# Cross-attention scores as products over 32 rows in four row groups, with queries masked by head parity

### What is the reference?

```python
q = _nan_clean(proj(hs, Wq, bq, S))
k = _nan_clean(proj(at, Wk, bk, T))
v = _nan_clean(proj(at, Wv, bv, T))
scale = max(math.sqrt(HD), 1e-08)
scores = jnp.einsum('bhsd,bhtd->bhst', q, k) / scale
scores = jnp.clip(scores, -50.0, 50.0)
...
attend = (attention_mask.astype(jnp.float32) > 0.5)[:, None, None, :]
scores = jnp.where(attend, scores, -10000.0)
scores = jnp.clip(scores, -50.0, 50.0)
probs = jax.nn.softmax(scores, axis=-1)
...
ctx = jnp.einsum('bhst,bhtd->bhsd', probs, v)
```

### Which lines change?

The order of the heads in the rows of the cross-attention query and key weights and biases is changed on the host, so that each group of 32 rows of a chunk holds two heads that belong to one bank of four. The query eviction now writes two versions of each chunk, one with the even heads' rows and one with the odd heads' rows set to zero. A scores product reads 32 rows of keys and 256 columns of queries (even version, then odd version), at its own row group of the array; eight products fill four banks, S0, S1, T1 and QB, and are all issued before the router's products.

```diff
@@ -157,8 +160,7 @@
         x1 = sb("x1", [P, D])
         x1b = sb("x1b", [P, D])
         x1T = sb("x1T", [P, KC, P])
-        qT = sb("qT", [P, KC, P])
-        q_blk = sb("q_blk", [P, HC, KC, P])
+        q_par = sb("q_par", [P, KC, 2, P])
         ex = sb("ex", [P, H, P])
 
...
@@ -299,6 +302,8 @@
             return (av_pr[:, PH * n:PH * n + PH],
                     p_self[:, PH * n:PH * n + PH].unsqueeze(2).to_broadcast([P, PH, HD, H]),
                     v_dt[:].unsqueeze(1).to_broadcast([P, PH, HD, H]))
+
+        s_banks = (S0, S1, T1, QB)
 
         block = es.enter_context(nc.Block())
@@ -408,24 +413,31 @@
                         ins = nc.tensor.matmul(G[:, 0:D], hidT[:, e], wd_sb[:, e], start=(e == 0), stop=(e == E - 1))
                     ins.then_inc(y_done, 1)
 
-                def scores(g):
+                def scores():
                     if tB is None:
                         return
-                    if g == 0:
-                        pe.wait_ge(kT_out, tB + 1)
-                        if tC is None:
-                            pe.wait_ge(r1_done, tB + 1)
-                        else:
-                            pe.wait_ge(hidT_out[1], tC + 1)
-                    elif g == 1 and tD is not None:
+                    pe.wait_ge(kT_out, tB + 1)
+                    pe.wait_ge(q_out, tB + 1)
+                    if tC is None:
+                        pe.wait_ge(r1_done, tB + 1)
+                    else:
+                        pe.wait_ge(hidT_out[0], tC + 1)
+                        pe.wait_ge(hidT_out[1], tC + 1)
+                        pe.wait_ge(hid_done[1], tC + 1)
+                    if tD is not None:
                         pe.wait_ge(r2_done, tD + 1)
-                    elif g >= 2:
-                        pe.wait_ge(exp_done[g - 2], tB + 1)
-                    c, h0 = g * GH // HC, g * GH % HC
-                    if c == 0:
-                        pe.wait_ge(q_spread, HC * tB + h0 + GH)
-                    nc.tensor.matmul((S0, S1)[g % 2][:], kT[:, c], q_blk[:, h0:h0 + GH, c, :],
-                                     start=True, stop=True).then_inc(scores_done[g], 1)
+                    if tP is not None:
+                        pe.wait_ge(v_out, tP + 1)
+                    elif tQ is not None:
+                        pe.wait_ge(v_out, tQ + 1)
+                    for c in range(KC):
+                        for g in range(SG):
+                            ins = nc.tensor.matmul(s_banks[g][:, 2 * P * c:2 * P * c + 2 * P],
+                                                   kT[RG * g:RG * g + RG, c],
+                                                   q_par[RG * g:RG * g + RG, c].rearrange("p e s -> p (e s)"),
+                                                   start=True, stop=True, tile_position=(RG * g, 0))
+                            if c == KC - 1:
+                                ins.then_inc(scores_done[g], 1)
 
                 def values(g):
                     if tB is None:
@@ -458,7 +470,7 @@
                 if tB is not None:
                     pe.wait_ge(attnT_out, tB + 1)
                     if after(tB, 1):
-                        pe.wait_ge(exp_done[2], tB)
+                        pe.wait_ge(exp_done[0], tB)
                     for c in range(KC):
                         ins = nc.tensor.matmul(S0[:, 0:D], attnT[:, c], wo_sb[:, c], start=(c == 0),
@@ -535,16 +547,13 @@
                     for c in range(KC):
                         ins = nc.tensor.transpose(T0[:, P * c:P * c + P], x2[:, P * c:P * c + P], ident[:])
                     ins.then_inc(x2T_done, 1)
-                scores(0)
-                scores(1)
+                scores()
                 if tD is not None:
                     pe.wait_ge(x2T_hid, tD + 1)
                     pe.wait_ge(x2T_lod, tD + 1)
                     for c in range(KC):
                         ins = split_matmul(T0[:, 0:E], x2T_hi[:, c], x2T_lo[:, c], rt_hi[:, c], rt_lo[:, c], c)
                     ins.then_inc(router_done, 1)
-                scores(2)
-                scores(3)
                 values(0)
                 values(1)
@@ -620,16 +629,8 @@
                     act.wait_ge(scores_done[g], tB + 1)
                     if after(tB, 1):
                         act.wait_ge(av_done, tB)
-                    nc.scalar.activation(flat(ex[:, GH * g:GH * g + GH]), (S0, S1)[g % 2][:], ACT.Exp,
+                    nc.scalar.activation(flat(ex[:, GH * g:GH * g + GH]), s_banks[g][:], ACT.Exp,
                                          scale=SCALE).then_inc(exp_done[g], 1)
-
-                def spread(h):
-                    if tB is None:
-                        return
-                    act.wait_ge(q_out, tB + 1)
-                    if after(tB, 1):
-                        act.wait_ge(scores_done[SG - 1], tB)
-                    nc.scalar.activation(q_blk[:, h], qT[:], ACT.Identity, scale=h_mask[:, h:h + 1]).then_inc(q_spread, 1)
 
                 if tD is not None:
                     act.wait_ge(av_done, tD + 1)
@@ -696,29 +697,24 @@
                 if tB is not None:
                     act.wait_ge(q_done, tB + 1)
                     if after(tB, 1):
-                        act.wait_ge(q_spread, HC * tB)
-                    for c in range(KC):
-                        ins = nc.scalar.activation(qT[:, c], T1[:, P * c:P * c + P], ACT.Identity,
-                                                   bias=bq_sb[:, c:c + 1])
+                        for g in range(SG):
+                            act.wait_ge(scores_done[g], tB)
+                    for c in range(KC):
+                        for e in range(2):
+                            ins = nc.scalar.activation(q_par[:, c, e], T1[:, P * c:P * c + P], ACT.Identity,
+                                                       bias=bq_par[:, e, c:c + 1], scale=par_mask[:, e:e + 1])
                     ins.then_inc(q_out, 1)
-                spread(0)
-                spread(1)
-                spread(2)
                 hidden_t(0)
                 hidden_t(1)
-                spread(3)
                 if tB is not None:
                     act.wait_ge(v2_done, tB + 1)
                     if after(tB, 1):
-                        act.wait_ge(scores_done[SG - 1], tB)
                         act.wait_ge(av_done, tB)
                     for c in range(KC):
                         ins = nc.scalar.activation(kT[:, c], U[:, P * c:P * c + P], ACT.Identity,
                                                    bias=bk_sb[:, c:c + 1])
                     ins.then_inc(kT_out, 1)
                     copy(v2[:, :, 0:HD], U[:, D:2 * D].rearrange("p (h d) -> p h d", d=HD)).then_inc(v2_out, 1)
-                spread(4)
-                spread(5)
                 if tD is not None:
                     act.wait_ge(pow2, tD + 1)
                     nc.scalar.activation(nmr2[:], nm2[:], ACT.Identity, scale=rstd2[:]).then_inc(nmr2_done, 1)
@@ -728,8 +724,6 @@
                     if tC is not None:
                         act.wait_ge(x2c_done, tC + 1)
                     nc.scalar.activation(x2[:], r2[:], ACT.Identity, bias=nmr2[:], scale=rstd2[:]).then_inc(x2_done, 1)
-                spread(6)
-                spread(7)
                 if tD is not None:
                     act.wait_ge(x2T_done, tD + 1)
...
@@ -1145,6 +1140,12 @@
             nc.vector.tensor_scalar(rs2[:], rs[:], rs[:], None, ALU.mult).then_inc(c_dve, 1)
             nc.vector.tensor_scalar(gam_rs[:], gam_sb[:], rs[:], None, ALU.mult).then_inc(c_gam, 1)
             dve.wait_ge(l_cross, 16 * 4)
+            dve.wait_ge(c_mask, 1)
+            nc.vector.tensor_reduce(par_mask[:], h_mask[:].rearrange("p (a e) -> p e a", e=2), AX, ALU.add
+                                    ).then_inc(c_par, 1)
+            dve.wait_ge(c_par, 1)
+            nc.vector.tensor_tensor(bq_par[:], bq_sb[:].unsqueeze(1).to_broadcast([P, 2, KC]),
+                                    par_mask[:].unsqueeze(2).to_broadcast([P, 2, KC]), ALU.mult).then_inc(c_bqp, 1)
             nc.vector.tensor_copy(bv_wide[:], bv_sb[:].unsqueeze(2).to_broadcast([P, KC, P])).then_inc(c_bvw, 1)
             nc.vector.tensor_scalar(att[:], mask_sb[:], 0.5, EX_HI, ALU.is_gt, ALU.mult).then_inc(c_att, 1)
@@ -1193,6 +1194,14 @@
         rscale=L0_xattn_residual_scale, router=L0_ffn_router_w, gate=L0_ffn_gate_proj, up=L0_ffn_up_proj,
         down=L0_ffn_down_proj).items()}
 
+    order = [GH * g + 2 * c + e for c in range(KC) for g in range(SG) for e in range(2)]
+
+    def by_group(w):
+
+        return w.reshape(H, HD, -1)[order].reshape(H * HD, -1)
+
+    a["wq2"], a["wk2"] = by_group(a["wq2"]), by_group(a["wk2"])
+    a["bq"], a["bk"] = by_group(a["bq"]), by_group(a["bk"])
     gu = np.stack([a["gate"], a["up"]]).reshape(2, 2, EH, KC, P, F).transpose(4, 3, 1, 0, 2, 5)
     laid = {
         "x": a["x"], "xT": transposed(a["x"]), "ctxT": transposed(a["ctx"]), "mask": a["mask"].T,
```

(9 more changed lines are left out.)

### What did one profiled run look like?

One profiled execution on the slowest core, in us unless ns is written; L12 is line 12 of the kernel. 1 busy time (PEld: TensorE's weight loads), 2 busy tenths in 40 slices (PEclk: granted clock), 3 DMA queues, 4 the chain that ended last, 5 costly groups with the idle time before them and its releaser, 6 DMA issues. The chain is left out here.

```text
span 532.7 us, 8951 instructions
## 1 busy us (share of the span) xinstructions
PE 422.3 (79%) x2372; PEld 313.2 (59%) x2372; DVE 468.6 (88%) x1018; ACT 304.2 (57%) x776; POOL 374.3 (70%) x336
## 2 busy tenths in 40 slices
PE   3332836998998989897889989698978898989985
PEld 2221515575766758474757667484747575758673
DVE  3999997899899999999999999999999999775462
ACT  3122624475574748575656748485756657667653
POOL 2885977959596968969596969789695969271010
PEclk9665769799798979899999989998999989999999
DMA  6610101010010001000000000010100000010000
GB/s 198 245 41 1 31 1 30 2 30 12 1 31 10 30 10 30 10 30 10 8 31 0 30 10 30 10 30 10 30 10 7 23 1 22 11 30 2 11 10 10
DMA packets 11827, 14.27 MB, mean 27 GB/s; under 512 B 2080, under 2 KB 10656, under 8 KB 11552
## 3 DMA queue, kind: packets, MB, share of 16 engines
q1 hardware_dynamic: 11808, 14.05, 8.3%
HBM read 11.95 MB, written 2.10 MB: 26 GB/s over the span
## 5 line engine op out<-in xcount | busy, mean ns | idle before, releaser
L816 POOL TENSOR_TENSOR qk_pr<-qk 128x512 f32<-128x512 f32 x119 | 158.9, 1361 | 12.5 <-ACT qk L585 12.5
L826 POOL TENSOR_TENSOR av_pr<-p_self,v_dt 128x512 f32<-128x512 f32 x122 | 160.5, 1333 | 0.0
L901 DVE TENSOR_REDUCE s_self<-qk_pr 128x32 f32<-128x512 f32 x128 | 85.0, 672 | 6.5 <-POOL qk_pr L816 3.2
L916 DVE TENSOR_REDUCE av_self<-av_pr 128x32 f32<-128x512 f32 x128 | 84.6, 673 | 1.4 <-POOL av_pr L826 1.2
L942 DVE TENSOR_SCALAR ex<-ex,ex_top 128x512 f32<-128x512 f32 x64 | 64.4, 1024 | 3.1 <-ACT ex L623 3.1
L841 POOL TENSOR_TENSOR rstd<-ve,neg_half 128x1 f32<-128x1 f32 x16 | 8.8, 551 | 82.9 <-DVE nm L1008 82.9
L427 PE MATMUL S<-q_blk,kT 128*128 128x512 f32 x128 | 64.2, 626 | 0.0
L408 PE MATMUL G<-wd_sb,hidT 128*128 128x256 f32 x256 | 58.2, 380 | 0.7 <-ACT hidT L585 0.7
L632 ACT ACTIVATE q_blk<-qT,h_mask 128x256 f32<-128x256 f32 x128 | 57.9, 506 | 0.5
L437 PE MATMUL U<-ex,v 128*17 128x128 f32 x512 | 24.5, 289 | 39.2 <-DVE ex L942 39.2
L408 PEld LDWEIGHTS G<-wd_sb,hidT 128*128 128x128 f32 x256 | 47.4, 190 | 7.3 <-ACT hidT L585 1.5
(11 more groups left out here) (170 smaller groups left out, 1172.9 us busy)
## 6 DMA issues: line engine op xcount, KB each, us to landing
xT_in<-xT_dram SPq DMA_DIRECT2D x16, 128.0 KB, 2.2
x_in<-x_dram SPq DMA_DIRECT2D x16, 128.0 KB, 2.3
ctxT_in<-ctxT_dram SPq DMA_DIRECT2D x16, 128.0 KB, 2.0
wgu_in<-wgu_dram SPq DMA_DIRECT2D x1, 2048.0 KB, 7.4
out_dram<-o_sb SPq DMA_DIRECT2D x16, 128.0 KB, 1.7
wd_sb<-wd_dram SPq DMA_DIRECT2D x1, 1024.0 KB, 9.4
wqkv_in<-wqkv_dram SPq DMA_DIRECT2D x2, 384.0 KB, 3.4
wo_sb<-wo_dram SPq DMA_DIRECT2D x2, 256.0 KB, 3.8
```

Source lines behind the costliest of these rows:

```text
L816: nc.gpsimd.tensor_tensor(*qk_factors(n), ALU.mult).then_inc(qk_prod, step_count(tQ, n, QK_HELP))
L826: nc.gpsimd.tensor_tensor(*av_factors(n), ALU.mult).then_inc(av_prod, step_count(tA, n, AV_HELP))
L901: nc.vector.tensor_reduce(s_self[:, PH * n:PH * n + PH], qk_pr[:, PH * n:PH * n + PH], AX, ALU.add).then_inc(qk_summed, 1)
L916: nc.vector.tensor_reduce(av_self[:, PH * n:PH * n + PH], av_pr[:, PH * n:PH * n + PH], AX, ALU.add).then_inc(av_summed, 1)
```

### How long did it take before?

| | |
|---|---|
| time, median of 3 (lowest to highest) | 535.16 us (533.18 to 535.4) |
| the profiled execution's own span | 532.7 us |
| TensorE busy, instructions | 422.3 us, 2372 |
| VectorE busy | 468.6 us, 1018 |
| ScalarE busy | 304.2 us, 776 |
| GpSimd busy | 374.3 us, 336 |

### Did it help?

Slower: a run takes 4.7% more time than it did.

| | before | after |
|---|---|---|
| time, median | 535.13 us (533.18 to 535.40, 4 runs) | 559.78 us (558.82 to 561.43, 4 runs) |
| ratio, 95% interval | | 1.0474 (1.0449 to 1.0499) |
| span of the profiled execution | 532.7 us | 558.0 us |

The kernel became 4.7% slower, while ScalarE lost 41 us of work (304.2 to 263.2) and TensorE 16 us (422.3 to 406.5). These are groups of the page after: values, clips, scores, and the query evictions in place of the spreads of the earlier trace rows.

What follows compares the result with a forecast made beforehand. The prediction took the vector engine to set the pace, busy 28.50 of a 29.85 us tile. Late clips, +8.4 us, and gains at both ends, -4 us, summed to +4.4 on 535.16: 539.5 us, range 528 to 552.

Steps and rivals of the forecast that it cites:

- The pace and the relief: Steady tile: the vector engine sets the pace; 57.9 us of spreads leave a scalar engine with over 11 us to spare.
- The row groups: Scores products: eight in four row groups run together, taking a quarter of 3.8 us a tile, about 0.95 us.
- The cause of the loss: Start of scores: all now stand behind the copy of v out of QB, ending at 331.55; before, they started at 330.20.
- 0.7 us for each of 12 tiles: Full tiles: late clips, from direct delay and missed gaps partly won back, add 0.7 us each, +8.4 us in all.
- The direct delay: First clip of a tile: starts near 333.1 instead of 332.67 because the scores wait, 0.4 us lost.
- The clips that meet GpSimd: Later clips falling under GpSimd's products: a missed gap costs up to 1.3 us, part won back where VectorE waits anyway.
- Both ends: -4 us: Start and end of the run, vector engine not full: shorter scores and missing spreads gain about 1 us in four tiles.

### Why was the prediction wrong?

It forecast 539.5 us in a range of 528 to 552, slower with a chance of 0.53. The direction came out; the size, 559.8 us, lies outside. The main cause of the loss is one wait, for ScalarE's copy of v out of the PSUM bank QB, ahead of all scores products: in the old kernel this wait alone cost 22 of the 25 us. The sum missed it in two terms by about the same amount: for nine steady tiles (between two stores of output) it had 6.3 us and 16.6 were measured, and for all the rest 2.1 - 4 = -1.9 us (three more tiles, and the gain at both ends), where +8.7 were measured.

**The pace and the relief.** It said that VectorE sets the pace and that the spreads come off an engine with time to spare. That held. With the scores no longer held up, by copying v out of QB earlier or by issuing only the products into QB, the fourth bank, late, a steady tile (the mean time from one store of output to the next, over the nine) took 29.30 and 29.34 us against 29.35 before. Eight spreads less and scores in 1.14 us buy nothing there.

**The row groups.** It took the eight products in four row groups to run together, in a quarter of 3.8 us, 0.95 us; the traces show 1.14 us. Right within 0.2 us.

**The cause of the loss.** It said that the scores would now stand behind ScalarE's copy of v out of QB and start late. That is the main cause: the old kernel with this one wait added took 557.3 us, 22 us over 535.1, and the new kernel with the wait kept from the first three banks took 537.5 us, 22 us under 559.8.

**The step that failed: 0.7 us for each of 12 tiles.** Measured were 1.84 us in each of nine steady tiles (31.19 against 29.35). Two parts were mis-sized or missing:

- The direct delay was put at 0.4 us. Measured were 0.9 us: before the change the first clip began 1.12 us after the copy of v ended, after it 2.01 us, and VectorE idled 0.94 us ahead of it. The estimate had 1.55 us in place of 2.01. It left out the 0.14 us from the copy's end to the first scores product, had 0.95 us for the products, which took 1.14, and 0.6 from the exponential's start to the clip, which took 0.74. With TensorE's idle time filled by useless products in the new and in the old kernel, so that the clock stood at 1.00 in both, these late clips cost 0.92 us a tile (30.14 against 29.22 us).
- The second price wasn't in the sum. TensorE, idle for 1.33 us before the scores and 1.48 us behind the router's products, fell to a granted clock of 0.50 from about 349.6 to 359.8 us, and the passes of the expert products behind the values took 0.63 us each instead of 0.40. The output projection behind them came late and VectorE waited for it, 8.1 us in nine tiles. With the idle time filled by useless products (the identity against a weight tile, the result never read) the clock stood at 1.00, VectorE no longer waited for that projection, a tile took 30.14 us and the kernel 547.9 us: of 1.84 us a tile, 1.05 go this way. But the lower clock alone isn't the price. Without the wait on the first three banks the same passes took 0.63 us in every steady tile too, the granted clock there was 0.87 against 0.85, and filling gained only 0.14 us a tile (29.34 to 29.20); in the kernel before it gained 0.13. By these runs the lower clock is dear only where the values are late as well and the output projection then sets the pace. The Trainium skill, "TensorE: Matmul & The Clock Gate", section "What's actually happening", puts it as "the default state is throttled, and activity releases the throttle". The trace agrees: 1.00 at 348.2 to 349.2 us, 0.50 from about 349.6 us in the idle stretch, 0.97 from 359.8 us behind steady products.

**The clips that meet GpSimd.** It feared up to 1.3 us a tile for missed gaps, part of it won back. The clips did grow, from 64.4 to 80.8 us in all, as all four of a tile now fell under GpSimd's products, where the last two did before. But later operations of VectorE no longer met them: the normalized attention, the sum of the two expert choices and the router's weights fell from 10.3, 14.8 and 11.5 us to 6.9, 3.3 and 3.6. That is 16.4 us more against 22.8 less, so by the trace the meetings moved and did not add; no run isolated this. The Trainium skill, "GPSIMD Engine Reference", section "1. Specifications", has GpSimd share its SBUF interfaces with VectorE, with contention where VectorE's instruction is in a 2-port mode or has two SBUF inputs. The trace shows a slowdown for some forms only: clips took 0.48 us alone and up to 1.37 us beside GpSimd, while the sums over 512 elements kept 0.67 us in both kernels; which condition the clips meet, no run here shows.

**Both ends: -4 us.** This term failed too. Shorter scores and missing spreads were to gain about 1 us for each of four tiles there; instead the kernel lost 5.6 us ahead of the nine steady tiles and 3.1 behind. The wait explains most of it: put alone into the old kernel, it cost 4.4 us ahead and 2.0 behind. With the fourth bank late the front was even with before or better (158.22 us against 159.69 at the store that opens the nine tiles), but the end, from the store that closes them, still took 113.0 us against 108.9. In that trace six expert passes behind the values took 2.7 and 2.4 us, where before the same took 1.5, again at the lower clock. That accounts for about 2 of the 4 us by the rows. Filling the idle time there did not bring it back (112.7 us), but in the old kernel the same kind of filling lengthened the end from 108.9 to 112.1 us, so it is no clean test, and what carries this last 0.7% stays open.

### What carries over to other kernels?

When a change takes one more PSUM bank, ask whose copy has to leave that bank first, and when. Here the bank at the end of the list held up all four, for the products were issued as one block. Let the products whose banks are free go first, or copy the bank out earlier; either gave back 20 to 22 us. Where TensorE idles, look at the granted clock behind the gap, and ask whether the products there lie on the path. The same slow expert passes, 0.63 us in place of 0.40, cost 1.05 us a tile where the values were already late, and 0.14 us where they weren't. Where they are on the path, the sum must carry them at their time at the lower level.

### What did the runs show of the hardware?

Eight products over 32 rows with 256 columns of f32 each, in four row groups and four banks, took 1.14 us together. The trace has two passes for each of these f32 products. Behind the first, the passes of one group lie 0.21 to 0.22 us apart, so the 16 passes one after another would take about 3.4 us (an estimate from that distance).

Useless products are no safe cure for the clock. In the new kernel with the wait they were worth 12 us (559.8 to 547.9); in the old kernel they cost 0.5% (ratio 1.0052, 1.0031 to 1.0073), and in the new kernel with the fourth bank late two of them took 3.64 us in a tile where the granted clock was 0.53, against 1.98 us at 1.00. What follows in the queue waits for them.
